# DLRM tower on one core: another order of the last tiles' Grams, packing and MLP

### What is the reference?

```python
# 2048 samples, 26 tables of 128-wide rows, bottom output 2048 x 128, all float32
e = jnp.stack([tbl_f[ids[:, f]] for f in range(26)], axis=1)
all_emb = jnp.concatenate([bottom_output[:, None, :], e], axis=1)     # 27 features
gram = jnp.einsum('bfd,bgd->bfg', all_emb, all_emb)
z = gram[:, TRIU_I, TRIU_J]                                           # 351 pairs
h = jnp.concatenate([z, bottom_output], axis=1)                       # 479
h = jnp.maximum(h @ W1 + b1, 0.0)                                     # 512
h = jnp.maximum(h @ W2 + b2, 0.0)                                     # 256
y = h @ W3                                                            # 1
```

### What was edited?

On TensorE, the Grams of the last pair's first tile move from before the MLP of the pair before into its first layer, between output blocks; the turns of the last pair's second tile are spread over the rest of that MLP and the next. The MLP of the last pair's first tile now stands ahead of the Grams of the second tile. The last MLP computes the bottom output's share of its first layer before it waits for the packing, in four PSUM banks instead of two. The last packing is issued from three queues (three DMAs each on SyncE, ScalarE, GpSimd) instead of two (six and three). ScalarE's order follows: its share of the last move comes after the first tile's MLP.

```diff
-LAST_PACKS = {"sp": [x for n, x in enumerate(TRIPLES) if n % 3 < 2],
-              "pool": [x for n, x in enumerate(TRIPLES) if n % 3 == 2]}
+LAST_PACKS = {q: TRIPLES[n::3] for n, q in enumerate(("sp", "act", "pool"))}
...
+        last_ps = mlp_ps + looked_ps
...
+                def first_layer(m, k, start, stop):
+                    n = chunk_rows[k]
+                    to = last_ps[m] if last else mlp_ps[m % 2]
+                    return pe.matmul(to[:, 0:width], w1[0:n, k, P * m:P * m + P], x_of(k, n), start=start, stop=stop)
+
+                if not last:
+                    pe.wait_ge(z_packed, PACKED * (j + 1))
                 if last:
+                    pe.wait_ge(y_ready, j)
+                    pe.wait_ge(looked_staged, NL * NWIDE)
+                    for m in range(M1):
+                        first_layer(m, CHUNKS, True, False)
                     for q in LAST_PACKS:
                         pe.wait_ge(last_packed[q], 16 * len(LAST_PACKS[q]))
...
-            look_up_phase(LAST)
             for h in range(HALVES):
-                grams(LAST, 0, h)
-            mlp(LAST - 1, 0, turn_of=LAST)
+                grams(LAST - 1, 1, h)
+            for g in range(NG - 1):
+                turn(LAST, 0, g)
+
+            def in_pair_before(step):
+                if step == M1 - HALVES - 1:
+                    turn(LAST, 0, NG - 1)
+                elif step < M1:
+                    if step >= M1 - HALVES:
+                        grams(LAST, 0, step - (M1 - HALVES))
+                else:
+                    turn(LAST, 1, step - M1)
+
+            def in_first_tile(step):
+                if step >= M1 - 1 and step - (M1 - 1) < 2:
+                    turn(LAST, 1, NG - 2 + step - (M1 - 1))
+
+            mlp(LAST - 1, 0, after=in_pair_before)
+            for g in range(M2, NG - 2):
+                turn(LAST, 1, g)
+            mlp(LAST, 1, P, 0, after=in_first_tile)
             for h in range(HALVES):
                 grams(LAST, 1, h)
-            mlp(LAST, 1, P, 0)
             mlp(LAST + 1, 1, P, P, last=True)
...
             look_up_phase(LAST)
-            mlp(LAST - 1, PAIR * (LAST - 1), grams_of=LAST)
+            mlp(LAST - 1, PAIR * (LAST - 1), grams_of=LAST, grams_at=M1 - HALVES)
+            mlp(LAST, B - PAIR, P)
             for h in range(HALVES):
                 move_gram_half(act, act.copy, last_moved, LAST, 1, h, range(0, NQUAD // 2))
-            mlp(LAST, B - PAIR, P)
-            mlp(LAST + 1, B - P, P)
+            pack_last(act, "act")
+            mlp(LAST + 1, B - P, P, last=True)
```

More of the change, by code:

```diff
@@ L381, in look_up_phase, with mlp, x_of @@
                         turn(i, 0, m)
-            def mlp(j, b, width=PAIR, at=0, grams_of=None, turn_of=None, first=False, last=False):
+            def mlp(j, b, width=PAIR, at=0, grams_of=None, turn_of=None, first=False, last=False, after=None):
+                def x_of(k, n):
+                    return z[0:n, k, at:at + width] if k < CHUNKS else bottom[b][:, at:at + width]
+                def first_layer(m, k, start, stop):
[4 more added lines that the diff above has]
+                    pe.wait_ge(z_packed, PACKED * (j + 1))
                 if last:
+                    pe.wait_ge(y_ready, j)
+                    pe.wait_ge(looked_staged, NL * NWIDE)
+                    for m in range(M1):
+                        first_layer(m, CHUNKS, True, False)
                     for q in LAST_PACKS:
                         pe.wait_ge(last_packed[q], 16 * len(LAST_PACKS[q]))
-                else:
-                    pe.wait_ge(z_packed, PACKED * (j + 1))
                 for m in range(M1):
@@ L393, in mlp @@
                         pe.wait_ge(y_ready, j)
-                    if m >= 2:
+                    if m >= 2 and not last:
                         pe.wait_ge(h1_ready, M1 * j + m - 1)
[L396 to L399, removed]
+                    for k in range(CHUNKS if last else CHUNKS + 1):
+                        mm = first_layer(m, k, k == 0 and not last, k == (CHUNKS - 1 if last else CHUNKS))
                     mm.then_inc(h1_done, 1)
@@ L404, in mlp @@
                         turn(turn_of, 1, m)
+                    if after is not None:
+                        after(m)
                 for m in range(M2):
@@ L415, in mlp @@
                             turn(turn_of, 1, g)
+                    if after is not None:
+                        after(M1 + m)
                 for k in range(M2):
@@ L579, in move_gram, with mlp @@
                 move_gram_half(act, act.copy, gram_moved, i, p, h, range(NQUAD))
-            def mlp(j, column, width=PAIR, grams_of=None, first=False):
+            def mlp(j, column, width=PAIR, grams_of=None, grams_at=0, first=False, last=False):
                 for m in range(M1):
@@ L587, in mlp @@
                         act.wait_ge(h2_done, M2 * j)
-                    act.activation(h1[:, m, 0:width], mlp_ps[m % 2][:, 0:width], ACT.Relu,
+                    act.activation(h1[:, m, 0:width], (last_ps[m] if last else mlp_ps[m % 2])[:, 0:width], ACT.Relu,
                                    bias=bias1[:, m:m + 1]).then_inc(h1_ready, 1)
-                    if grams_of is not None and m < HALVES:
-                        move_gram(grams_of, 0, m)
+                    if grams_of is not None and 0 <= m - grams_at < HALVES:
+                        move_gram(grams_of, 0, m - grams_at)
                 for m in range(M2):
```

### What does the profiler show before the change?

The page is one execution under the profiler, slowest core; times in us unless marked ns, Lnnn a source line. Parts: engine busy times, 40 slices in busy tenths (PEclk is TensorE's granted clock), DMA queues, the critical chain, the costliest instruction groups (busy, mean ns, idle before and its releaser), DMA issues.

```text
span 396.0 us, 12415 instructions
## 1 busy us (share of the span) xinstructions
PE 321.9 (81%) x5364; PEld 253.6 (64%) x5364; DVE 229.0 (58%) x373; ACT 149.9 (38%) x280; POOL 279.0 (70%) x299
## 2 busy tenths in 40 slices
PE   0287777399998989699999979699999899449868
PEld 0165555377786768476867658476867677338657
DVE  1699999339368935588197806497297712211310
ACT  2224532345242534261525233261516243705232
POOL 5777777777777777777777777777777777777110
PEclk9999999679999999899999989899999999858998
DMA  5576774425422552226322632226323532232100
GB/s 135 180 185 189 191 201 102 132 53 131 124 68 56 131 126 68 56 61 165 80 66 65 163 85 68 56 63 164 81 66 75 150 83 68 62 89 55 43 21 0
DMA packets 32344, 39.15 MB, mean 99 GB/s; under 512 B 9274, under 2 KB 25313, under 8 KB 32292
## 3 DMA queue, kind: packets, MB, share of 16 engines
q0 software_dynamic: 9312, 18.94, 19.3%
q10 hardware_dynamic: 14038, 9.97, 10.3%
q1 hardware_dynamic: 8942, 9.47, 8.1%
HBM read 35.25 MB, written 0.01 MB: 89 GB/s over the span
## 4 chain that ended last, share of the span: by engine, by line
PE 30%; DVE 24%; POOL 15%; issue 12%; DMA 10%; SPq 7%; ACT 1%; POOLq 0%; DVEq 0%
DVE onehot L462 20%; POOL rows L310 15%; PE gram_ps L366 10%; PE mlp_ps L398 8%; PE looked_ps L340 7%; DMA ids_wide<-ids_looked 4%; DMA z<-gram 4%; SPq L276 3%; PE turned L352 3%; SPq L238 3%; DVE embT L220 3%; DMA rows<-tbl,ids_now 2%; DVE parts L480 1%; ACT gram L210 1%; SPq L228 1%
## 5 line engine op out<-in xcount | busy, mean ns | idle before, releaser
L310 POOL DMA_INDIRECT rows<-tbl,ids_now x288 | 275.1, 955 | 90.7 <-issue 84.2
L462 DVE TENSOR_SCALAR onehot<-ids_wide,row_number 128x513 fp32r<-128x513 int32 x256 | 172.4, 738 | 41.7 <-PE looked_ps L340 30.8
L340 PE MATMUL looked_ps<-onehot,parts 125*128 125x512 f32 x512 | 140.5, 419 | 29.9 <-DVE parts L480 24.3
L340 PEld LDWEIGHTS looked_ps<-onehot,parts 125*128 125x128 f32 x512 | 95.8, 197 | 58.5 <-issue 20.1
L220 DVE COPY embT<-turned 128x512 f32<-128x512 f32 (+2 forms) x84 | 48.4, 587 | 102.7 <-PE turned L352 102.7
L210 ACT COPY gram<-gram_ps 27x432 f32<-27x432 f32 x124 | 63.4, 511 | 78.2 <-PE gram_ps L366 77.1
L366 PE MATMUL gram_ps<-embT 128*27 128x27 f32 x4096 | 55.8, 198 | 26.8 <-issue 14.2
L366 PEld LDWEIGHTS gram_ps<-embT 128*27 128x27 f32 x4096 | 47.0, 108 | 41.7 <-issue 26.6
L352 PE MATMUL turned<-identity,rows 128*128 128x128 f32 x288 | 49.0, 284 | 10.1 <-DMA rows<-tbl,ids_now 8.2
L398 PE MATMUL mlp_ps<-z,w 126*128 126x256 f32 (+1 forms) x216 | 51.8, 379 | 5.2 <-DMA z<-gram 5.2
L352 PEld LDWEIGHTS turned<-identity,rows 128*128 128x128 f32 x288 | 35.9, 144 | 21.2 <-DMA rows<-tbl,ids_now 9.7
(11 more groups left out here) (20 smaller groups left out, 50.6 us busy)
## 6 DMA issues: line engine op xcount, KB each, us to landing
ids_wide<-ids_looked ACTq DMA_DIRECT2D x32, 256.5 KB, 5.2
rows<-tbl,ids_now POOLq DMA_INDIRECT x288
gram<-tbl SPq DMA_DIRECT2D x6, 500.0 KB
ids_wide<-ids_looked SPq DMA_DIRECT2D x4, 256.5 KB, 16.5
bottom<-bottomT SPq DMA_DIRECT2D x8, 128.0 KB, 2.4
gram<-tbl ACTq DMA_DIRECT2D x2, 500.0 KB
z<-gram SPq DMA_DIRECT2D x7, 78.0 KB
w<-W ACTq DMA_DIRECT2D x1, 512.0 KB
```

What stands on the lines that cost most here:

```text
L310: pool.indirect_dma_start(rows[p][:, GATHERED.index(f), :], None, tables[f - 1], bass.IndirectOffsetOnAxis(ap=ids_now[:, slot, f - 1:f], a ...
L340: mm = pe.matmul(looked_ps[n % 2][:], parts[0:VROWS, n, part, HALF_CHUNKS * half + c, :], onehot[built(q, n, half) % BUILT][0:VROWS, c, 0: ...
L462: ins = dve.tensor_scalar(onehot[h % BUILT][:, c, :], ids_wide[:, n % WIDE_SLOTS, :, 0:RUN], row_number[:, k:k + 1], None, ALU.is_equal)
```

### How fast was the old version?

| | |
|---|---|
| time, median of 3 runs (lowest, highest) | 395.08 us (394.94, 397.81) |
| the profiled execution: its own time, its span | 397.84 us, 396.0 us |
| busy over the span: TensorE products, weight loads | 81%, 64% |
| busy over the span: VectorE, ScalarE, GpSimd | 58%, 38%, 70% |
| granted TensorE clock (share of full) at 350 to 355 us, 355 to 360, 360 to 385, 385 to 390 | 0.50, 0.53, 1.00, 0.70 |
| one packing DMA's issue on SyncE's queue, median of the 18 in the last two waves | 748 ns |
| one packing DMA, issue to landing, min / median / max, where the trace has it | 2.1 / 2.2 / 4.3 us |

### What was expected?

It took the last gathers' chain and TensorE's program-order queue as the bound. Grams 11 us later, less 2.3 (third queue) and 1.4 (fewer products), gave about +7, taken as +6.4: 401.5 us, range 397.5 to 405.5.

### Did it help?

Run time went up by 2.7%.

| | before | changed |
|---|---|---|
| time, median of 6 runs each (lowest to highest) | 396.55 us (394.94 to 397.81) | 408.49 us (403.49 to 410.35) |
| the profiled execution: its own time, its span | 397.84 us, 396.0 us | 408.87 us, 407.0 us |
| busy over the span: TensorE products, VectorE, ScalarE, GpSimd | 81%, 58%, 38%, 70% | 80%, 56%, 37%, 68% |

The changed kernel is slower: its time is 1.0266 times that of the kernel before, with a 95% interval of 1.0201 to 1.0331. The ratio is taken without the two disturbed runs of the changed kernel (409.89 and 410.35 us), so it is a little lower than the ratio of the medians in the table; the median of the other four is 407.6 us.

What follows compares the result with a forecast made beforehand.

Steps and rivals of the forecast that it cites:

- main mechanism: On TensorE's program-order queue, the first tile's MLP now stands in front of the second tile's Grams: 11 us lost.
- The first tile's z is not won earlier.: Packing of the last pair's first tile: nine issues and the landing put z near 378.5, so nothing is won.
- The Grams end near 389, 11 us late, but near 387 without part of the clock loss.: Second tile's Grams end near 389 instead of 377.9, 11 us lost; near 387 without part of the clock loss.
- Three packing queues give back 2.3 us.: Last packing: three issues per queue instead of six bring the last z 5.8 us after the Grams, not 8.1.
- 24 instead of 32 products behind the last z give back 1.4 us, and take 4 us.: Last MLP's first layer: 24 instead of 32 products behind the last z take 4 us instead of 5.46, saving 1.4.
- counter-case: Not slower if TensorE stays at full clock, first-tile z lands at 375.5 and Grams meet no stall: about 396 us.

### Why was the prediction right in direction and too small in size?

The prediction said slower, 401.5 us with 405.5 as the upper end; measured were 408.49. Its main mechanism was right; the terms of the sum were mis-sized, all towards a smaller loss, most of all the gain from a third packing queue (2.3 us forecast, 0.46 measured). (1.5 us of the miss is the base: it started from 395.08 us, and the kernel before took 396.55 in the six runs.)

**The main cause.** TensorE runs in program order, and the change put the MLP of the last pair's first tile ahead of the Grams of its second tile. In the kernel before those Grams started at 372.64, as soon as VectorE had placed the last gathered rows; now TensorE first waits 4.53 us for the first tile's packed z and then works 8.36 us on its MLP and two turns. The Grams end at 389.97 instead of 377.92 us, and everything behind them (move, packing, last MLP) shifts by as much. With that order alone put into the kernel before, the time went from 396.9 to 407.8 us; with the order alone undone in the changed kernel with two packing queues, it fell from 409.7 to 399.1. Either way 10.6 to 10.9 us, and the whole change cost 10.5 (by the ratio) to 11.9 (by the medians). In the traces the order alone made the Grams end 9.8 us later (387.72); the other 2.25 us of the 12.05 go mostly with the first tile's z, which landed at 375.16 with the order alone and at 377.12 in the changed kernel. Before the change, that same MLP had filled the wait for the last packing and cost nothing.

**"The first tile's z is not won earlier."** Right. It was forecast near 378.5 and came at 377.1. The pair-before MLP started 3.3 us earlier, but the first tile's Grams moved from ahead of it into its first layer, and the last of their moves ended at 368.6, after which nine packing issues in a row and a landing took 8.4 us. With the order alone changed, the nine issues took as long but began at 366.7, when the pair-before MLP's first layer was done. So z was not only not won earlier; the Grams inside that layer made it come 2 us later. The intent, to finish the first tile while the last gathers run, couldn't be met: the last gather's rows were placed by 372.6 in the kernel before, and the changed kernel's first tile had its z only 4.5 us after that time.

**"The Grams end near 389, 11 us late, but near 387 without part of the clock loss."** The 389 was close (389.97, so 12 us late), and the 387 wrong: the clock loss came in full. TensorE idled 4.5 us ahead of the MLP, and its first layer took 5.47 us, against 3.60 for the same 32 products in the kernel before (377.92 to 381.52), at a granted clock of 1.00. The longer wait doesn't account for it: with the order alone changed, the same layer took 5.47 us after 1.94 us of idle time. Granted clock in the changed kernel from 375 to 380 us: 0.78, and 0.87 in the next 5. The Trainium skill's page "TensorE: Matmul & The Clock Gate" (Part 1, on the clock gate) says that a monitor drops the array to 1.2 GHz after idle time and gives 2.4 GHz back after sustained work; the trace agrees, with 1.00 granted from 393 to 394 us and 0.50 from 395 to 396, in the wait for the last z, and six products of 128 columns in 1.49 us at the lower clock against 0.83 at the higher.

**"Three packing queues give back 2.3 us."** This is the step that failed most: 0.46 in the two traces (7.65 instead of 8.11 us from the last Gram to the last z), 0.4 with the third queue alone taken away. The sum counted issues only. Counted from the last Gram, the issues did end 2.2 us earlier, but the last DMA then landed 4.56 us after its issue instead of 2.77. In one of four traces with three queues (the one with the first tile's packing split) the last z came after 6.8 us instead of 7.65, so the gain isn't always as small. In the densest microsecond the DMA engines were 53% busy, where the kernel before had at most 25%. The Trainium skill's page "DMA: Bandwidth & Descriptors", section "Issuing engines are not separate DMA queues", says that DMAs of all issuing engines run on the same 16 DMA engines and interleave, so that several issuers save only issue time. The trace agrees as far as it goes; which part of the landing grew was not isolated.

**"24 instead of 32 products behind the last z give back 1.4 us, and take 4 us."** Mis-sized: they took 4.84 us, and the gain was 0.58 us between the traces. With the bottom products last again and nothing else changed, the stretch grew by 0.77 us (1.03 from the landing) and the time by 0.35, which is within the scatter. The sum priced the eight products at the average of a stretch that ran in part at the lower clock (5.46 us for 32). At full clock 32 products took 3.60 us (the first tile's MLP in the kernel before) and 24 took 2.68 (with the Grams first again and two packing queues), so the eight are worth some 0.9 us. What the lower clock added was not less with fewer products: 1.7 to 1.9 us in three traces with 32, 1.7 to 2.7 in four with 24. Nor did the longer idle time ahead make it grow: 32 products took 5.46 us after 1.7 us of idle time and 5.34 after 8.0.

Put together: the prediction's +11 -2.3 -1.4 = about +7, taken as +6.4, should have been +12.05 -0.46 -0.58 = +11.0, which is the difference of the spans (407.0 and 396.0). The counter-case it named, full clock and z at 375.5, didn't come.

### What carries over to other kernels?

On an engine that runs in program order, work that the end of the kernel waits for goes ahead of work that has slack, even if the latter is "older": here an MLP that had filled a DMA wait for free cost its whole length and its own input wait once it stood in front of the last Grams. Before moving work forward, write down when its input lands, not when its predecessor ends. And when several small DMAs are spread over more queues, count the landing as well as the issue: 2.2 us of issue saved were worth 0.4.

### What did the runs show of the hardware that was not expected?

- The landing of a small packing DMA isn't a constant, even for the same piece. The last one (3 KB) landed in 1.76 us at the end of nine issues from SyncE alone and in 3.16 where the nine were split over SyncE and GpSimd. The last but one (7.5 KB) landed in 2.77 us at the end of six issues from SyncE beside GpSimd's three, and in 4.56 on ScalarE's queue as one of three queues. On ScalarE's queue an issue also took longer (median 902 ns, SyncE 744, GpSimd 597).
- TensorE pauses in the last tile's 256 Grams in every kernel, and waits for nothing that the profile shows: once for 1.7 to 2.0 us in seven of the eight traces (1.94 before, 1.72 in the changed kernel), and twice (1.48 and 2.51) with two queues and the Grams first. The cause was not tested; the pauses make 1.7 to 4 us of the critical path.
- Seven traces show what the lower clock adds to the last MLP's products behind the wait for z: 1.7 to 2.7 us, whether TensorE had idled 1.7 or 8 us and whether 24 or 32 products followed.
